# An attention and expert kernel: V as the stationary operand, GpSimd dividing the probabilities, routing by matched replacement, shares kept in planes

## What was changed

The product of the probabilities with V has V as its stationary operand (128 rows by 64 columns), so that its output is already transposed; two heads are written to the two halves of the output's partitions. The division by the sum of the exponentials moves ahead of it: VectorE takes the reciprocal and GpSimd multiplies the probabilities. The routing keeps groups and experts by replacing the eight-wide maxima's matches with a mark. A share's row is (plane, partition, tile), where the plane is the number of chosen experts of the token with a lower number; the first three planes are loaded and added as soon as the experts that can write to them are done. The order of the work changes on every engine. Three loads of the start move from SyncE's queue to ScalarE's. The diff, cut; removed functions stand in the listing above.

SyncE, the end:

```diff
+            sv = shares[0:SHARES, :].rearrange("(k p t) d -> k p t d", p=P, k=TOPK)
+            ov = out.rearrange("(t p) d -> p t d", p=P)
+            sp.wait_ge(s["steps_ready"], 2)
+            for k in range(TOPK - 1):
+                counts = [sp.value_load(share_landed[0:1, n:n + 1], min_val=1, max_val=16 * BODIES) for n in range(k * UNROLL, (k + 1) * UNROLL)]
+                for r in range(UNROLL):
+                    sp.wait_ge(added[r], counts[r])
+                for h in range(HALVES):
+                    sp.dma_start(y_all[:, k, h * HALF:(h + 1) * HALF, :], sv[k][:, h * HALF:(h + 1) * HALF, :]).then_inc(plane_in[k][h], 16)
```

GpSimd, all steps:

```diff
+            def scatter_pair(b, par, pair):
+
+                for n in range(2 * pair, 2 * pair + 2):
+                    pool.indirect_dma_start(
+                        dispatch, bass.IndirectOffsetOnAxis(ap=slot_now[:, par, n:n + 1], axis=0), xn2[:, par, n // TOPK, :], None).then_inc(scattered, 16)
+
+            def scatter_last(b, par):
+                scatter_pair(b, par, 3)
+                pool.tensor_copy(cw[:, TPB * b:TPB * b + TPB, 0:EXPERTS], xn2[:, par, :, D:D + EXPERTS]).then_inc(s["cw_kept"], 1)
+
+            def scatter_first(b, par, paced):
...
+
+                wait_apart(pool, s["slots_ready"], b + 1)
+                if b >= 1:
+                    pool.wait_ge(scattered, 16 * TPB * TOPK * b)
+                scatter_pair(b, par, 0)
+                for pair, (event, nth) in enumerate(paced, 1):
+                    wait_apart(pool, s[event], nth)
+                    scatter_pair(b, par, pair)
+
+            def share(b, j):
+
+                pool.wait_ge(s["share_ready"], TPB * b + (j + 1))
+                for hp in range(HEADS):
+                    ins = pool.tensor_scalar(probs[:, j, hp, :], probs[:, j, hp, :], prcp[:, j, hp:hp + 1], None, ALU.mult)
+                ins.then_inc(s["probs_shared"], 1)
+
+            share(0, 0)
+            share(0, 1)
...
+            for b in range(1, BATCHES):
+                share(b, 0)
+                if b >= 3:
+                    scatter_last(b - 3, (b - 3) % 2)
+                share(b, 1)
+                if b >= 2:
+                    scatter_first(b - 2, b % 2, (("attT_psum", b + 1), ("scores_psum", TPB * (b + 2)) if b + 1 < BATCHES else ("proj_psum", TPB * b + 1)))
+            scatter_last(BATCHES - 3, (BATCHES - 3) % 2)
             split_chunk(3)
```

ScalarE, the step (removed lines left out here and below):

```diff
+                first = isinstance(b, int) and b == 0
+                if front2 and not first:
+                    norm(b + 2)
                 if front:
                     q_out(b + 1)
                     k_out(b + 1)
+                if first:
                     v_out(b + 1, 1 - par)
+                if tail2:
+                    chosen_out(b - 2)
                 probs_out(b, 0)
+                if front2:
+                    round_context(b + 2, par, nth)
+                if front and not first:
+                    v_out(b + 1, 1 - par)
                 probs_out(b, 1)
+                if first:
+                    act.wait_ge(s["norm1"], 3)
+                    norm(b + 2)
+                if not front:
+                    silu(0, 0)
+                    silu(0, 1)
                 if tail:
                     norm2_out(b - 1)
...
+                if front:
+                    exps(b + 1, 0)
+                attend_out(b)
                 if tail:
                     gate_exps(b - 1)
+                if front2:
+                    norm_out(b + 2)
+                if front:
+                    exps(b + 1, 1)
+                if tail:
                     norm2_keep(b - 1)
...
                 if not front:
                     for c in range(WHOLE, 6):
                         round_chunk(c)
...
                     silu(1, 0)
                     silu(1, 1)
...
```

TensorE:

```diff
                 ins.then_inc(s["pT_psum"], 1)
 
...
+            def attend(b, par, front):
+
+                pe.wait_ge(s["pT_ready"], TPB * (b + 1))
                 pe.wait_ge(s["v_ready"], b + 1)
                 if front:
...
+                    pe.wait_ge(s["k_ready"], b + 2)
+                else:
                     pe.wait_ge(s["x1_ready"], TPB * b)
...
+                for k in range(KD):
+                    y = psF[:, 1, k * LQ:(k + 1) * LQ].rearrange("p (j q) -> p j q", j=TPB)
                     for t in range(2):
...
             def ranks(b):
 
                 pe.wait_ge(s["chosen_ready"], b + 1)
+                pe.wait_ge(s["q_ready"], min(b + 4, BATCHES) if isinstance(b, int) else b + 4)
                 pe.matmul(psG[:, 0:32], earlier[:, :], chosen[:, 0, :], start=True, stop=True)
                 pe.matmul(psG[:, 32:64], earlier[:, :], chosen[:, 1, :], start=True, stop=False)
                 pe.matmul(psG[:, 32:64], ones[:, :], chosen[:, 0, :], start=False, stop=True)
                 pe.matmul(psG[:, 64:96], ones[:, :], chosen[:, 0, :], start=True, stop=False)
                 pe.matmul(psG[:, 64:96], ones[:, :], chosen[:, 1, :], start=False, stop=True)
+                for j in range(TPB):
+                    ins = pe.matmul(psF[0:EXPERTS, 2, j * P:(j + 1) * P], chosen[:, j, :], same[:, :], start=True, stop=True)
+                ins.then_inc(s["chosenT_psum"], 1)
+
+            def rank_index(b):
+
                 index = psG[:, 128:128 + TPB * EXPERTS]
...
+                pe.matmul(index, same[:, :], token_parts[:, 0:1].to_broadcast([P, TPB * EXPERTS]), start=True, stop=False)
+                pe.matmul(index, same[:, :], spread(token_parts[:, ds(TPB * b + 1, TPB)], 2, EXPERTS), start=False, stop=False)
+                pe.wait_ge(s["chosenT_ready"], b + 1)
+                for j in range(TPB):
+                    ins = pe.matmul(index[:, j * EXPERTS:(j + 1) * EXPERTS], chosenT[:, j, :], planes_of[:, :], start=False, stop=j == TPB - 1)
+                ins.then_inc(s["rank_psum"], 1)
...
             def step(b, par, front, front2, tail, tail2):
+                first = isinstance(b, int) and b == 0
                 if front:
                     proj_q(b + 1)
                     proj_k(b + 1, 1 - par)
...
+                if first:
                     proj_v(b + 1, 1 - par)
+                if tail2:
+                    ranks(b - 2)
                 probs_T(b, 0)
+                if tail2:
+                    rank_index(b - 2)
+                if front and not first:
+                    proj_v(b + 1, 1 - par)
                 if not front:
                     pe.wait_ge(s["x1_ready"], TPB * (b - 1) + 1)
                     shared_up(0, 0)
...
                 probs_T(b, 1)
...
                 if front:
                     scores(b + 1, 0)
                 else:
...
+                    pe.wait_ge(s["pT_ready"], TPB * b + 1)
+                    shared_up(0, 1)
+                if front2:
+                    norm_T(b + 2)
+                if tail:
+                    norm2_T(b - 1, 1 - par)
+                attend(b, par, front)
+                if tail:
+                    gate(b - 1)
                 if front:
                     scores(b + 1, 1)
                 else:
```

VectorE, functions:

```diff
+            def share(b, j):
+
+                dve.wait_ge(s["probs_ready"], TPB * b + (j + 1))
+                dve.reciprocal(prcp[:, j, :], psums[:, j, :]).then_inc(s["share_ready"], 1)
+
             for loaded, t0, t1 in (("x0_in", 0, TPB), ("x1_in", TPB, 2 * TPB), ("xr_in", 2 * TPB, TILES)):
...
+            def route_pairs(b):
 
                 dve.wait_ge(s["gate_exp"], b + 1)
...
+                e = gexp[:, :, :].rearrange("p t (g c) -> p (t g) c", c=GSIZE)
+                dve.tensor_tensor(pairs[:, :, 0:3], e[:, :, 0:3], e[:, :, 1:4], ALU.add)
+                dve.tensor_tensor(pairs[:, :, 3:5], e[:, :, 0:2], e[:, :, 2:4], ALU.add)
+                st.did(dve.tensor_tensor(pairs[:, :, 5:6], e[:, :, 0:1], e[:, :, 3:4], ALU.add), "pairs")
+                dve.reciprocal(grcp[:, :], gsum[:, :])
+
+            def route_groups():
+                st.need("pairs")
+                st.did(dve.tensor_reduce(gsum2[:, :, 0:GROUPS], pairs[:, :, :].rearrange("p (t g) c -> p t g c", t=TPB), X, ALU.max), "groups")
+
+            def route_top_groups():
+                st.need_apart("groups", s["consts"])
+                for j in range(TPB):
+                    ins = dve.max(gtop[:, j, FILL:], gsum2[:, j, :])
+                st.did(ins, "group order")
+
+            def route_keep():
+                st.need_apart("group order", s["consts"])
+                for j in range(TPB):
+                    ins = dve.match_replace(gkept[:, j, :], gtop[:, j, 0:8], gsum2[:, j, :], MARK)
+                st.did(ins, "groups kept")
+
+            def route_mask():
+                st.need("groups kept")
+                for j in range(TPB):
+                    ins = dve.scalar_tensor_tensor(masked[:, j, 0:EXPERTS].rearrange("p (g c) -> p g c", c=GSIZE), spread(gkept[:, j, 0:GROUPS], 2, GSIZE), MARK,
```

(164 more changed lines are left out.)

308 lines of the change are left out of this document (90 added, 218 removed).

## The computation

```python
x = x + xattn(layernorm(x), ctx_768)       # 4 heads of 64; softmax(q k^T / 8) v, then Wo and bo
x = x + ffn(layernorm(x))
# ffn, for each of the 2048 tokens xf:
scores = softmax(xf @ gw + gb)             # 32 experts in 8 groups of 4
group_scores = sum(top_k(scores by group, 2))
kept = top_k(group_scores, 4)              # 4 groups of 8
weights, indices = top_k(scores where its group is kept, 4)
y = sum over the 4 of weight * ((silu(xf @ w1e + b1e) * (xf @ w3e + b3e)) @ w2e + b2e)
z = (silu(xf @ sw1 + sb1) * (xf @ sw3 + sb3)) @ sw2 + sb2
return x + y + z
```

## The kernel as it stood

| | us |
|---|---|
| time, median of 3 (lowest to highest) | 385.05 (383.34 to 386.02) |
| time of the profiled execution | 379.79 |
| its span | 378.0 |
| attention steps, each | 17.5 to 18.1 |
| from 150.18 to 212.50, shared expert | 62.3 |
| from 212.50 to 346.00, experts' loop | 133.5 |
| from 346.00 to 378.00, sums and stores: VectorE busy 20.66, TensorE 0 | 32.0 |
| busy: PE / DVE / ACT / POOL | 324.9 / 269.0 / 189.6 / 170.0 |

### Profiler output for the unedited kernel

One profiled execution on the slowest core, in us unless ns is written; L12 is line 12 of the kernel. 1 busy time (PEld: TensorE's weight loads), 2 busy tenths in 40 slices (PEclk: granted clock), 3 DMA queues, 4 the chain that ended last, 5 costly groups with the idle time before them and its releaser, 6 DMA issues.

```text
span 378.0 us, 9793 instructions
## 1 busy us (share of the span) xinstructions
PE 324.9 (86%) x2356; PEld 283.8 (75%) x2357; DVE 269.0 (71%) x906; ACT 189.6 (50%) x622; POOL 170.0 (45%) x201
## 2 busy tenths in 40 slices
PE   3799999999999998999899999999999999982000
PEld 2588989888887887877787889898989898970000
DVE  4766596969696968697985476676767676752497
ACT  2475676666675735626222466665656565640000
POOL 4611202625354453485544056666666566655000
PEclk9989999999999999999999999999999999997555
DMA  7997436583821462122232455656565566532999
GB/s 231 330 359 240 141 118 207 193 260 136 289 106 52 146 263 71 69 71 78 71 127 88 137 165 172 194 174 197 173 195 179 175 195 192 181 123 85 351 410 349
DMA packets 34277, 68.95 MB, mean 182 GB/s; under 512 B 5323, under 2 KB 25836, under 8 KB 33356
## 3 DMA queue, kind: packets, MB, share of 16 engines
q1 hardware_dynamic: 27292, 47.54, 39.0%
q0 software_dynamic: 6960, 21.11, 15.4%
HBM read 39.87 MB, written 28.77 MB: 182 GB/s over the span
## 4 chain that ended last, share of the span: by engine, by line
PE 54%; DVE 19%; issue 8%; DMA 7%; ACT 4%; SPq 3%; ACTq 1%; POOL 1%; DVEq 0%; POOLq 0%
PE psS L1150 8%; PE psF L947 5%; DMA xn2T_all<-dispatch 5%; PE psF L1150 5%; PE psF L90 4%; PE psS L1139 4%; PE psF L1159 4%; PE psS L90 3%; DVE w L1614 2%; DVE nmax L1216 2%; PE psS L926 2%; PE psF L882 2%; PE psF L1046 2%; PE psS L934 2%; SPq L120 2%
## 5 line engine op out<-in xcount | busy, mean ns | idle before, releaser
L647 POOL DMA_INDIRECT shares<-xn2T_all,e_number x81 | 83.1, 1026 | 59.6 <-issue 26.6
L603 POOL DMA_INDIRECT dispatch<-work,slot_now x64 | 62.8, 981 | 93.6 <-issue 40.6
L1150 PE MATMUL psS<-work,arena 128*128 128x128 f32 x432 | 57.1, 275 | 0.0
L1150 PEld LDWEIGHTS psS<-work,arena 128*128 128x128 f32 x432 | 52.6, 192 | 0.1
L847 ACT ACTIVATE work<-psS 128x256 f32<-128x256 f32 x81 | 31.0, 384 | 17.1 <-PE psS L1139 12.2
L1594 DVE SCALAR_TENSOR_TENSOR work<-psS,b,work 128x128 f32<-128x128 f32 x54 | 18.9, 351 | 27.2 <-ACT work L858 27.2
L1597 DVE COPY arena<-w 128x512 f32 x81 | 35.1, 434 | 2.0 <-issue 2.0
L1139 PE MATMUL psS<-ident,xn2T_all 128*128 128x128 f32 x162 | 31.4, 277 | 3.0 <-DMA xn2T_all<-dispatch 1.8
L710 ACT ACTIVATE arena<-psS,nmax 128x256 f32<-128x256 f32 x64 | 29.3, 485 | 8.6 <-DVE nmax L1216 8.6
L1159 PE MATMUL psF<-w,work 128*128 x108 | 32.5, 382 | 0.5 <-DVE work L1594 0.5
L1139 PEld LDWEIGHTS psS<-ident,xn2T_all 128*128 128x128 f32 x162 | 21.4, 141 | 14.2 <-DMA xn2T_all<-dispatch 4.5
(11 more groups left out here) (223 smaller groups left out, 796.9 us busy)
## 6 DMA issues: line engine op xcount, KB each, us to landing
xn2T_all<-dispatch SPq DMA_DIRECT2D x81, 160.0 KB, 2.2
w<-in_w SPq DMA_DIRECT2D x6, 1536.0 KB, 8.1
w<-shares SPq DMA_DIRECT2D x7, 1024.0 KB, 11.2
dispatch<-padding SPq DMA_DIRECT2D x8, 640.0 KB, 9.8
w<-in_w SPq DMA_DIRECT2D x1, 2304.0 KB, 8.0
out<-x SPq DMA_DIRECT2D x7, 256.0 KB, 10.1
hs_ctx<-in_ctxT SPq DMA_DIRECT2D x8, 192.0 KB, 3.4
x<-in_x SPq DMA_DIRECT2D x1, 1536.0 KB, 9.7
```

What stands on the lines that cost most here:

```text
L603: pool.indirect_dma_start(dispatch, bass.IndirectOffsetOnAxis(ap=slot_now[:, par, j * TOPK + k:j * TOPK + k + 1], axis=0), xn2[:, par, j, ...
L647: pool.indirect_dma_start(shares, bass.IndirectOffsetOnAxis(ap=e_number[:, u:u + 1], axis=0), e_y[:, u, :], None).then_inc(added[u], 16)
L1150: ins = pe.matmul(hidden_bank(u)[:, m * P:(m + 1) * P], e_w13k[:, u % UNROLL, k, m * INTER:(m + 1) * INTER], e_xT[:, u % 3, k, :], start=( ...
```

## Measured

Change in run time: +7.4%.

The changed kernel takes 409.11 us (median of 10, 406.8 to 410.13) against 383.28 us before (median of 10): a ratio of 1.074, 95% interval 1.069 to 1.079. It is slower by about 26 us. The profiled execution spans 407.4 us, 29.4 us more than before.

The account below looks back on a forecast made before the run. TensorE was taken to set the attention steps' pace, with 17.38 us of work in 17.85. From 385 us, 6 for the steps, 10 at the end and 1 for start and shared experts came off: 368 us, range 359 to 379.

Parts of the forecast that it names:

- GpSimd has room for eight products: Attention steps: GpSimd, busy 8.05 of 17.85 us a step, can take on eight products of 256 elements.
- The prediction's way to a slower kernel, 390 us: Attention steps: column halves run in turn, TensorE waits for routing every step, 15 us more against 10 saved; slower 0.06.
- Column halves overlapping: Attention product with V: two heads run at once in the array's column halves, 1.8 us instead of 3.6.
- 0.8 us a step left over: Attention steps: of 2.5 us taken off TensorE, about 0.8 us a step remains as gain, 6 us in all.
- The routing in the way of TensorE: Attention steps: TensorE wants VectorE's routing result, a 4.5 us chain, earlier, ahead of the probabilities' transposes; this limits the gain.
- 10 us at the end: After the last experts: early fetches of three planes let adds fill VectorE's wait, 343.15 to 354.30 us, saving about 10 us.
- 1 us at the start and in the shared experts' stage: Kernel start and shared experts: together perhaps 1 us saved.

## Looking back

### Why the prediction was wrong

**The main cause.** The kernel lost 26 us because GpSimd's multiplications of the probabilities stand in a cycle that every attention step has to run through once. One multiplication of 128 by 256 elements took 0.945 us, a step has eight, and around them GpSimd's program holds scatters of 1.27 us each (0.97 busy and a gap) back until the attention product is done. TensorE transposes the probabilities only after the last multiplication. The steps went from 17.8 to 22.9 us. Part of that is the clock: behind its last wait for GpSimd, TensorE worked 5.67 us at a granted clock of 0.53, by estimate 2.7 us a step more than at the full one. With 16 of 256 columns multiplied, all waits and the order kept, the steps took 15.9 us and the kernel 373.8, against 379.6 for the kernel before beside it. With the price kept and the scatters placed together behind the eight multiplications, without waiting for TensorE, the steps took 18.7 us and the kernel 388.2, 8.6 us more than before instead of 26. So the price is needed for the loss of the steps, and most of that loss needs the place as well.

The start lost 5 us. The eight multiplications of the first sequence (7.3 us) stand before its first product; with 16 columns multiplied that product came 3.1 us earlier. The other 1.9 us stay open, and the number is rough: with VectorE multiplying, three kernels with the same start had their first product at 30.9, 31.8 and 32.6 us.

**The step that failed** is the sentence that GpSimd has room for eight products. It compared busy time with the length of a step: 8.05 us of 17.85 before. By that measure it was even true afterwards, 15.7 us busy in 23.5. But an engine that works in program order, with a wait for TensorE in the middle, cannot use its idle time for work that stands behind that wait: GpSimd stood idle for 27.4 us before its scatters, waiting for the product. The question to ask was what GpSimd does between the product of one step and the transposes of the next: some 5 us of scatters, 3.7 of multiplications, 2.6 of scatters and a copy, 3.9 of multiplications, 16 us with the waits between. The price of a multiplication stood nowhere in the sum either. The profile of before has GpSimd subtract 512 elements in 1.27 us, 2.5 ns an element, which gives an estimate of 0.64 us for 256; it measured 0.945. The prediction's way to a slower kernel, 390 us, was also sought in the wrong place: in column halves that run one after another and in TensorE waiting for the routing.

**Column halves overlapping: right.** The prediction estimated 1.8 us for the product with V if two heads run at once in the two halves of the array's columns, and 3.6 if not. The product runs in 1.90 us, in place of two runs of 1.73 to 1.81 us. The Trainium skill, page "TensorEngine Tiling (Array Packing)", section "Tiling Modes", says that different tiles of the array load weights and multiply in parallel; the trace agrees for two tiles of 64 columns.

**0.8 us a step left over: not in this kernel.** The steps became 5.1 us longer. The gain was forecast for a step in which nothing but TensorE and the routing counts; there it is right in sign and too small. With 16 columns multiplied the step was 15.9 us, 1.9 us under before.

**The routing in the way of TensorE: harmless as written, but near an edge.** In the changed kernel TensorE waited at most 0.5 us for the chosen experts. When VectorE did the multiplications and one group of four stood ahead of that result, the wait was 1.7 us, the granted clock of the following 9.6 us was 0.64, and the kernel took 393.4 us, 1.036 of the time before. With the group behind the result the wait was 0.66 us, the clock stayed at 1.00, and the kernel took 372.6 us, 0.980 of the time before. This is a difference of some 21 us from the order of two neighbours.

**10 us at the end: too large.** The prediction had three of the four planes of shares fetched while the last experts finish, so that their adds fill VectorE's wait of 11.15 us. The end took 31.7 us from VectorE's last expert operation on, 3.1 less than before. The overlap failed for two of the three planes: only the first plane's fetch was issued before that operation ended at 375.68 us, the second at 381.61 and the third at 385.95. Two costs that the sum left out held them back. Beside the first plane's fetches a scatter needed 7.25 us to land, against 2.42 for the last one before and also where no fetch ran beside it. And SyncE reads six counters ahead of each plane, about 3.3 us, during which it issues nothing. The wait to be filled was also misread: in the kernel before, the last scatter had landed at 348.79 us, and the 5.5 us from there to VectorE's first add were the first fetch and its issue. With VectorE multiplying, the kernel took 393.4 us with the early fetches and 400.2 without; but in the late order the reading of 18 counters, some 10 us, stands behind the last landing, so the worth of an early fetch by itself was not measured. Nor was the planes' other shape tried.

**1 us at the start and in the shared experts' stage: wrong sign.** The start lost 5.0 us, some 3.1 of them to the multiplications, while the shared experts' stage gained 2.0 us.

### What to carry to other kernels

Before work is moved to an idle engine, write down that engine's program between the two events that bracket the work, with its waits, and add up the durations along it; busy time over the step says only whether the work could fit in the best order. Keep whatever a critical engine is waiting for ahead of work that nobody waits for yet, and hold paced transfers out of a queue that has become part of a cycle. When TensorE must wait, the wait can cost more than its own length: behind a wait of 1.7 us a step, some 3.5 us a step went to the lower clock here.

### What the runs showed of the hardware

GpSimd was slow at a simple operation: `tensor_scalar` on 128 by 256 float32 took 0.913 us at the least in 64 of them (median 0.922), and 0.316 us at the least for 16 columns; the difference is 2.5 ns an element. VectorE needed 0.348 us at the median for the same operation. The Trainium skill, page "GPSIMD Engine Reference", section 4.1 "Engine selection", calls GpSimd about half as fast for operations with two inputs and roughly at line rate for one; here, with one tensor input, it took 2.6 times as long as VectorE, and the measurement decides.

VectorE was slowed in return. Its normalization of 128 by 256 elements runs 16 times in the changed kernel: the twelve that ran beside a GpSimd multiplication took 0.55 to 0.91 us, the four that did not 0.41, as all 16 do in the kernel before and with VectorE multiplying. With the scatters placed together one took 0.41 us beside a multiplication too, so the slowing is not in every case. The Trainium skill, page "SBUF — State Buffer", section "SBUF: two separate sides", says that GpSimd and some VectorE operations, such as those in a two-port mode, share a pair of ports, which the one that starts first holds for its whole instruction. The slower normalization agrees with that, though no run shows the ports themselves. It did not set the step: between 60 and 160 us TensorE waited at most 0.5 us at a time for the routing on VectorE.

The granted clock fell behind single waits: to 0.64 over 9.6 us behind one of 1.7 us, to 0.53 over 5.67 us in the changed kernel, whose last wait was 3.67 us, and not at all behind the 0.66 us of the fastest version.
